# A four-layer gated cross-attention stack on one core: other places for the early value pieces and the norm tiles at two layer ends

**Profile.** One profiled execution on the slowest core, in us unless ns is written; L12 is line 12 of the kernel. 1 busy time (PEld: TensorE's weight loads), 2 busy tenths in 40 slices (PEclk: granted clock), 3 DMA queues, 4 the chain that ended last, 5 costly groups with the idle time before them and its releaser, 6 DMA issues.

```text
span 2828.4 us, 45548 instructions
## 1 busy us (share of the span) xinstructions
PE 2714.3 (96%) x14480; PEld 2269.5 (80%) x14480; DVE 1744.0 (62%) x3407; ACT 1116.0 (39%) x3084; POOL 828.0 (29%) x707
## 2 busy tenths in 40 slices
PE   6997999999999998899999999899999999999998
PEld 5885788888888887677888888678878888888886
DVE  4756645545545546587999999745444555555557
ACT  3542333333333333135666666421124444434442
POOL 4002333333333332323222222155522212222200
PEclk8998999999999999999999999999999999999999
DMA  5001111111111111111111101021211100000000
GB/s 147 14 5 62 38 38 45 37 37 44 37 38 44 38 37 37 39 34 38 34 33 31 33 31 33 23 56 57 56 45 34 31 24 27 27 28 27 27 5 30
DMA packets 59805, 106.17 MB, mean 38 GB/s; under 512 B 7184, under 2 KB 11536, under 8 KB 59536
## 3 DMA queue, kind: packets, MB, share of 16 engines
q1 hardware_dynamic: 56448, 96.49, 12.2%
q10 hardware_dynamic: 3216, 7.81, 0.8%
HBM read 100.09 MB, written 2.10 MB: 36 GB/s over the span
## 4 chain that ended last, share of the span: by engine, by line
PE 90%; DVE 6%; ACT 2%; issue 1%; DMA 0%; POOL 0%; ACTq 0%; DVEq 0%; POOLq 0%
PE four L608 50%; PE outp L608 24%; PE value L608 9%; PE turned L957 4%; PE turned L730 1%; DVE stats L1611 1%; DVE xt_lo L1640 0%; DVE x L1848 0%; PE turned L655 0%; DVE nt L1739 0%; DVE probs L1753 0%; DVE x L2054 0%; PE value L655 0%; ACT vc L1231 0%; DVE probs L1635 0%
## 5 line engine op out<-in xcount | busy, mean ns | idle before, releaser
L579 POOL TENSOR_TENSOR w_hi<-raw,zero 128x512 fp32r<-128x512 f32 x347 | 372.6, 1074 | 1849.4 <-PE four L608 628.9
L1848 DVE SCALAR_TENSOR_TENSOR x<-outp,g_inv,x 128x512 f32<-128x512 f32 x768 | 552.6, 748 | 388.8 <-PE outp L608 388.1
L583 POOL TENSOR_TENSOR w_lo<-raw,w_hi 128x512 fp32r<-128x512 f32 x352 | 453.9, 1290 | 32.1 <-ACT w_hi L1231 4.9
L608 PE MATMUL four<-xt_hi,w_lo 128*128 128x512 f32 x1024 | 429.4, 419 | 10.4 <-DVE xt_lo L1640 10.4
L608 PE MATMUL four<-xt_hi,w_hi 128*128 128x512 f32 x1024 | 404.7, 395 | 0.0
L608 PE MATMUL four<-xt_lo,w_hi 128*128 128x512 f32 x1024 | 403.7, 394 | 0.0
L608 PE MATMUL outp<-w_hi,a_lo 128*128 128x512 f32 x800 | 326.4, 408 | 18.6 <-DVE a_lo L1944 9.6
L608 PE MATMUL outp<-w_hi,a_hi 128*128 128x512 f32 x800 | 317.1, 396 | 0.0
L608 PE MATMUL outp<-w_lo,a_hi 128*128 128x512 f32 x800 | 315.9, 395 | 0.0
L1231 ACT ACTIVATE pT<-turned 128x512 f32<-128x512 f32 x320 | 192.7, 602 | 238.7 <-PE turned L957 180.8
L1436 ACT ACTIVATE probs<-probs,top 128x128 f32<-128x128 f32 x512 | 199.6, 391 | 210.2 <-DVE top L1892 125.9
(11 more groups left out here) (275 smaller groups left out, 4525.6 us busy)
## 6 DMA issues: line engine op xcount, KB each, us to landing
raw<-in_stream SPq DMA_DIRECT2D x352, 256.0 KB, 2.6
ctx_raw<-in_ctx_t ACTq DMA_DIRECT2D x4, 512.0 KB, 6.2
x<-in_x_in ACTq DMA_DIRECT2D x2, 1024.0 KB, 11.6
kz<-kT SPq DMA_DIRECT2D x32, 64.0 KB, 2.7
pb<-in_position_bias ACTq DMA_DIRECT2D x1, 2048.0 KB, 8.2
out<-x SPq DMA_DIRECT2D x8, 256.0 KB, 2.0
qw<-in_qweight ACTq DMA_DIRECT2D x1, 768.0 KB, 3.8
ln_w<-in_ln_weight ACTq DMA_DIRECT2D x1, 256.0 KB, 3.0
```

The lines of the kernel that those rows point to most:

```text
L579: pool.tensor_tensor(w_hi[:, k, :], raw[:, k % RAW, :], zero[:, :].to_broadcast([P, D]), ALU.add)\
L583: pool.tensor_tensor(w_lo[:, k, :], raw[:, k % RAW, :], f32(w_hi[:, k, :]), ALU.subtract)\
L608: m = pe.matmul(out_, l, r, start=start, stop=stop, skip_group_check=True)
L1848: dve.scalar_tensor_tensor(out=x[:, b, :], in0=O[no_f(k) % 2][:, :], scalar=scale, in1=x[:, b, :], op0=ALU.mult, op1=ALU.add)\
```

**Timings so far.**

| | before |
|---|---|
| median of 3 runs | 2828.01 us |
| the profiled execution | 2830.24 us |
| its span in the trace | 2828.4 us |
| TensorE matmuls busy | 2714.3 us (96%) |
| VectorE busy | 1744.0 us (62%) |
| ACT busy | 1116.0 us (39%) |
| GpSimd busy | 828.0 us (29%) |
| mean granted TensorE clock | 0.989 |
| share of TensorE in the chain that ended last | 90% |

**Computes.**

```python
x = x + tanh(g_xattn[1]) * L1_xattn(layernorm(x), ctx, mask, position_bias, ...)  # 32 heads of 128
x = x + tanh(g_ffn[1])   * L1_ffn(layernorm(x), W_base, gate_W, A, B)   # dense + top-2 mixture of low-rank experts
x = x + tanh(g_xattn[2]) * L2_xattn(layernorm(x), ctx, ...)             # rms-normed q and k, 8 kv heads
x = x + tanh(g_ffn[2])   * L2_ffn(layernorm(x), ...)                    # gated SiLU with low-rank parts
x = x + tanh(g_xattn[3]) * L3_xattn(layernorm(x), ctx, Wq, Wk, Wv, Wo)  # its values of ctx: Vc
...
def _layernorm(x, axis=-1, eps=1e-05):
    m = jnp.mean(x, axis=axis, keepdims=True)
    v = jnp.var(x, axis=axis, keepdims=True)
    return (x - m) / jnp.sqrt(v + eps)
```

**Patch.** The order of the work moves; what is computed does not. Piece 1 of the next layer's values goes behind the last `values` of the attention. In layer 3 piece 0 goes from step 63 to step 62, behind the turn, and in step 61 two output tiles go ahead of the sums of squares. ACT evicts pieces 0 and 1 in step 64 of the attention, ahead of its wait for x. In both feed-forwards the norm tiles come in pairs between the value pieces, with A0 behind six tiles, piece 6 between the last tiles and A1, and piece 7 behind A1; the weight chunk A moves ahead of the value chunks in the stream.

```diff
 NORM_ORDER = {
-    n: [("early", 2), ("early", 3), ("ln", 0)]
-    + [w for j in range(1, 5) for w in ((("early", 3 + j),) if n and j < 4 else ()) + (("ln", j),)]
-    + [("A" if n else "R", 0), ("ln", 5)] + ([("early", 7)] if n else []) + [("ln", 6), ("ln", 7), ("A" if n else "R", 1)]
-    for n in range(3)}
+    0: [("early", 2), ("early", 3)] + [("ln", j) for j in range(5)]
+    + [("R", 0), ("ln", 5), ("ln", 6), ("ln", 7), ("R", 1)]}
+for _n in (1, 2):
+    NORM_ORDER[_n] = [("early", 2), ("early", 3), ("ln", 0), ("ln", 1), ("early", 4), ("ln", 2), ("ln", 3),
+                      ("early", 5), ("ln", 4), ("ln", 5), ("A", 0), ("ln", 6), ("ln", 7), ("early", 6), ("A", 1),
+                      ("early", 7)]
...
             else:
-                order += early
+                order += [(f"F{n}", ("A",))] + early
         out += order
-        out += [(f"F{n}", c) for c in MLP_ORDER[n]]
+        out += [(f"F{n}", c) for c in MLP_ORDER[n] if n not in (1, 2) or c != ("A",)]
...
                     if k < L.NU:
                         scores(k, it)
-                    if n < 3 and L.NU - 1 <= k <= L.NU:
-                        early(n + 1, k - (L.NU - 1))
+                    if n == 1 and k == L.NU - 1:
+                        early(2, 0)
                     if 1 <= k <= L.NU:
                         turn(k - 1, it)
                     if n == 2 and L.sums_head(k) and not L.parts(k):
+                        output(k - L.lag_o, it, range(2))
                         q_squares(L.sums_head, k, it)
+                        output(k - L.lag_o, it, range(2, B))
+                    if n == 2 and k == L.NU - 2:
+                        early(3, 0)
...
-                    if L.has_O(k) and not (n in (1, 2) and L.parts(k)):
+                    if L.has_O(k) and not (n in (1, 2) and (L.parts(k) or n == 2 and L.sums_head(k))):
                         output(k - L.lag_o, it)
                     if L.has_V(k):
                         values(k - L.lag_v, it)
+                    if n < 3 and k == L.NU:
+                        early(n + 1, 1)
...
             def early_out(n, no):

-                if no == 2:
+                if n == 1 and no == 2:
                     early_out(n, 0)
                     early_out(n, 1)
...
                     for j in range(len(L.value_pieces(k))):
                         leave_bank(lambda i, j=j: L.value_pieces(i)[j], k, it)
+                    if n < 3 and k == L.NU:
+                        early_out(n + 1, 0)
+                        early_out(n + 1, 1)
```

**Forecast.** TensorE, busy 96% of the span, was taken to bound the kernel, so only its idle stretches could be won: 3.4 + 1.9 + 4.8 + 2.1 = 12.2 us, so 2816 us, range 2810 to 2822.

**Outcome.** Run time stayed within half a per cent, down by 0.37%.

The changed kernel takes 2820.54 us (median of 7 runs, 2816.34 to 2823.09) against 2829.11 us of the kernel before in 7 runs (2826.79 to 2834.16). The ratio of the means (2819.6 and 2830.2 us) is 0.9963, 95% interval 0.9951 to 0.9974: faster by 0.37%, about 10.5 us, with 7 to 14 us inside the interval. The two medians lie 8.6 us apart. The profiled execution took 2816.34 us (span 2814.5 us); it is the fastest of the seven, so the 13.9 us between the two profiled spans is more than the 10.5 us that the runs give the change.

The account below looks back on a forecast made before the run.

Parts of the forecast that it names:

- Feed-forward 2: Norm stage up to the logits: waits for low halves, 2.8 us, and for the eviction, 0.7 us, won; 3.4 us in all.
- End of layer 2: Attention end of layer 2: waits for evictions, x and a_lo partly won, together 1.9 us.
- The three terms: End of layer 2: evictions 0.5 us, capped by the norm chain; x 1.0 us; a_lo 0.4 us, as its wait reopens earlier.
- End of layer 3: Attention end of layer 3: moved pieces win 2.3 us, eviction wait and slow matmuls behind it 2.5 us; 4.8 us.
- The forecast's own terms: End of layer 3: step 62 a_lo wait 1.5 us, reopened waits 1.6, last step 1.6, x 1.0; given as 2.3 us.
- Feed-forward 3: Norm stage of layer 3: wins 2.8 us, pays 0.7 us for evicting piece 7 ahead of the first gate piece; 2.1 us.
- The way to the other side: Norm tiles waiting 0.8 us each and piece 0 some 5 us at each end add about 20 us: 2836 us; slower 0.04.

**Why the prediction held in its total and missed in two steps.**

The forecast was 2816 us, 12.2 us under the kernel before, with a range of 2810 to 2822; measured were 2820.54 us, and by the ratio (0.9963, 0.9951 to 0.9974) the change is worth about 10.5 us. The time is in the range and the direction is right. The chance of 0.78 went to faster by over 0.3%: the ratio says 0.37%, but the interval begins at 0.26%, and the median is above the 2819.5 us named for that mark. The main cause is what was forecast: waits of TensorE for the low halves of the normed tiles (2.8 us in each of the two feed-forwards), for ACT's evictions (1.5 and 2.1 us) and for the low parts of the attention's values (a_lo) and the additions to x are filled with value pieces that need none of them, or with output tiles. With the norm order and its chunk alone the kernel took 0.9984 of the time before, with the attention ends alone 0.9989. Measured from event to event, every stage but that of the router recurs within about 0.1 us over the traces that share its code, save for one slow stretch told of below, so the stages say more than the totals, whose runs spread by 7 us. The stages give 2.1 us at the end of layer 2, 4.1 in feed-forward 2 up to the logits, -2.3 in its router, 3.3 at the end of layer 3 and 2.3 in feed-forward 3, together 9.5 us. The two misses below, 2.3 and 1.5 us, go the same way; that the total still fell in the range is owed to the range's 6 us on that side, not to a sum that had seen the router.

- **Feed-forward 2, forecast 3.4 us.** The forecast took the waits for the low halves and for the eviction behind A as won in full. Up to the logits it won 4.1 us (20.10 for 24.20 us between the first norm transpose and the logits). The waits of 2.8 us and 0.7 us are gone, and no norm tile but the first waits for its rows; the other 0.6 us lies in the busy time of the matmuls between (20.10 us for 20.68), and no run separates its cause. The missed step is what lies behind: the sum took those microseconds as won for good, but the next stage is led by VectorE's router chain, and it grew from 22.33 to 24.67 us. Two costs were left out of the sum.
  - 1.0 us of VectorE. Its operations with two inputs in SBUF stretched beside GpSimd's weight splits: the same small operation took 1.10 us during a split and 0.22 us without. With piece 7 behind A1 four whole splits fall beside the router chain, before it was three and a tail. With piece 7 put back ahead of A1 and the chunk A back behind the value chunks it was three and a tail again, the chain took 12.66 us for 13.56 and the stage ahead paid 0.8 us, so that swap is about even. The two edits were made together; which of them moves the splits was not told apart. The Trainium skill, in "SBUF — State Buffer", section "SBUF: two separate sides", says that VectorE and GpSimd share a port pair as an exclusive lock, held for the whole instruction by whichever starts first, and that VectorE takes it for two SBUF inputs (against a GpSimd operation that reads SBUF) or in its two-port modes. The trace agrees: the reduction with one input took 0.22 us beside splits and without them, while two-input operations (up to 1.33 us) and a copy (up to 1.30 us) stretched. The operation of 1.10 us started 0.02 us behind a split of 1.04 us and ended 0.08 us behind it. Where VectorE started first, at the start of layer 3's attention, its addition took 0.68 us and the low part of a split 1.69 us, with 1.29 us elsewhere.
  - 1.3 us of clock. TensorE waits twice for VectorE's additions to x in this stage, and behind one of the waits its matmuls start 0.43 instead of 0.23 us apart for some 3 us. In the kernel before this stretch lay in the third dense tile and was hidden, as the fourth had to wait 0.94 us for VectorE anyway. In all four traces with the old norm order it lay there. In all three with norm pairs it lay in the fourth tile (in one of them in the third as well), and nothing hid it: from the start of that tile to the router weights 9.6 to 9.9 us instead of 8.3 to 8.4. It did not go away when piece 7 was put back. Whether the idle time removed further ahead puts the drop off was not tried.
- **End of layer 2, forecast 1.9 us: 2.1 us.** The three terms, 0.5 us for the evictions, 1.0 for x and 0.4 for a_lo, held one by one. The wait for evictions of 1.47 us became a wait of 0.86 us for normed rows, since the chain from the last addition to x through statistics and reciprocal root to the rows takes longer than two value pieces; with the evictions alone, this stage won 0.7 us (forecast 0.5). The wait for x fell from 1.19 to 0.30 us, and the wait for a_lo moved a step ahead and shrank from 1.61 to 1.17 us.
- **End of layer 3, forecast 4.8 us: 3.3 us.** This term was sized wrong, and twice. The slow matmuls behind the 2.1 us wait for evictions were counted as a cost that the change removes, 2.5 us with the wait, but they came in one of three traces. In the two others with the same wait of 2.08 us the matmuls behind it ran at full clock, and the stage took 42.82 us in the one with unchanged attention ends, not 44.34. Against that trace the evictions add 1.4 us. And the moved pieces brought 1.9 us and not 2.3, and not where the forecast had it. Piece 0 in step 62 fills a wait for a_lo of 1.53 us, and the two output tiles in step 61 fill one of 1.53 us for the sums of squares, which the forecast left out. In their place waits for x of 1.43 and 0.98 us and for a_lo of 0.39 and 0.28 us opened, so that these two moves together won nothing (3.1 us for 3.1): VectorE is the later engine there. The gain is that of the last steps, as in layer 2. The forecast's own terms, 1.5 - 1.6 + 1.6 + 1.0 us, add up to 2.5 and not to its 2.3.
- **Feed-forward 3, forecast 2.1 us: 2.3 us.** 2.8 us of waits for the low halves went and a wait of 0.7 us for the eviction of piece 7 came, both as forecast.
- **The way to the other side.** For a slower kernel, 2836 us, the forecast named two costs: norm tiles behind the first pair that wait for their rows, and a piece 0 that waits for its weights since the chunk A goes ahead of them. Neither wait stands in the trace of the changed kernel at the two layer ends.
- **What the profiled spans add.** They differ by 13.9 us. Of this, 1.5 us is the slow stretch in layer 3's end and 2.3 us lie at the start of its attention loop. There 1.2 us is again a slow stretch (granted clock 0.83 over 10 us before, 1.00 after); both stretches are in the one trace of the kernel before and in none of the others. The other 1.1 us is a wait of TensorE for ACT's copy of the values, behind an addition on VectorE that meets a split of GpSimd. It was 1.5 us in three traces (the changed kernel, the ends alone, the moved pieces alone) and 2.4 to 2.6 us in the other four (the kernel before, the pairs alone, the evictions alone, piece 7 put back). If it follows the change and is no accident of when a split starts, the stages give 10.6 us; no run tells that.

What stays open: why the slow stretch comes behind one wait and not behind another, and so how much of the two slow stretches in the trace before is in the average run of that kernel. Waits of 2.0 to 2.6 us were followed by it in some places and executions and not in others.

**What to carry to other kernels.**

Filling a wait on the busiest engine is worth its length only up to the next chain on another engine: look at which chain ends just behind it (here the norm's statistics, then the router), and read the gain from one shared event to the next, also past the stage that was changed. A slow clock seen behind a wait in a single trace is not yet a term of the sum; a stretch that recurs is one, and it costs nothing while another engine's wait hides it, so a change that moves it can expose it. When work is put later, ask which slots it frees later, and what the engine that refills them shares with the engine on the path.

**What the runs showed of the hardware.**

- A 128x64 VectorE operation with two SBUF inputs took 0.22 us by itself and up to 1.33 us beside GpSimd's split operations of 1.04 and 1.29 us; a reduction of the same size took 0.22 us in both cases.
- Which of the two starts first decides who pays: a 128x512 addition on VectorE took 1.80 us when it started 0.04 us behind a split operation, which took 1.28 us; where it started 0.15 us ahead of one it took 0.68 us, and the split operation 1.69 us.
- Waits of TensorE of 2.0 to 2.6 us were followed by about 3 us at 1.2 GHz in some places and executions and by none in others, and the three waits of 3.1 to 3.5 us in the router stages were all followed by it; each such stretch costs 1.3 to 1.5 us where nothing hides it. Executions of one kernel spread over 7 us (2816.34 to 2823.09), with a mean granted clock between 0.987 and 0.990.
